# A bias added in PSUM by TensorE instead of by VectorE, in a two-layer graph network

### What is the reference?

```python
def _L0_gnn_ref(x, adj, W, a1, a2, W1, b1, W2, b2, W3, b3, W4, b4):
    Wh = jnp.einsum('nf,hfd->hnd', x, W)
    e_src = jnp.einsum('hnd,hd->hn', Wh, a1)
    e_dst = jnp.einsum('hnd,hd->hn', Wh, a2)
    e = jax.nn.leaky_relu(e_src[:, :, None] + e_dst[:, None, :], ALPHA)
    e = jnp.where(adj[None] > 0, e, NEG)
    att = jax.nn.softmax(e, axis=-1)
    h = jax.nn.elu(jnp.einsum('hnm,hmd->hnd', att, Wh))
    enc = jnp.transpose(h, (1, 0, 2)).reshape(x.shape[0], -1)
    out = jax.nn.relu(enc @ W1.T + b1)      # 512 -> 256
    out = jax.nn.relu(out @ W2.T + b2)      # 256 -> 128
    out = jax.nn.relu(out @ W3.T + b3)      # 128 -> 256
    return out @ W4.T + b4                  # 256 -> 512
...
h = jnp.maximum(_layernorm(x, axis=-1), 0.0)
x = x + _L0_gnn_ref(h, adj, ...)
h = jnp.maximum(_layernorm(x, axis=-1), 0.0)
x = x + _L1_gnn_ref(h, adj, ...)            # attention over the listed pairs
```

### What was edited?

For each tile `mlp_out` opens the PSUM bank with a product of a row of ones (1 x 128) and the row of b4 (1 x 512), and its two products add to it. `add_to_x` loses its addition of b4 in PSUM. The wait for b4's load moves from VectorE to TensorE.

```diff
@@ mlp_out(t)
                 pe.wait_ge(z3_ready, 2 * b + 2)
                 if t >= 2:
                     pe.wait_ge(x2_ready, t - 1)
+                if t == 0:
+                    pe.wait_ge(weights1_in, 16)
+                mm(bank[5 + t % 2][:], ones[0:1, :], b4_row[0:1, :], start=True, stop=False)
                 for k in range(2):
                     last = mm(bank[5 + t % 2][:], z3[:, k, u * P:(u + 1) * P], w4_sb[:, k, :],
-                              start=(k == 0), stop=(k == 1))
+                              start=False, stop=(k == 1))
                 last.then_inc(w4_summed, 1)
@@ add_to_x(t)
                 dve.wait_ge(w4_summed, t + 1)
                 if t == 0:
-                    dve.wait_ge(weights1_in, 16)
                     dve.wait_ge(x_early, 16 * GT)
-                link(v.tensor_tensor(bank[5 + t % 2][:], bank[5 + t % 2][:], b4_row[:], ALU.add))
                 v.tensor_tensor(x_all[:, t, :], bank[5 + t % 2][:], x_all[:, t, :], ALU.add).then_inc(x2_ready, 1)
```

### What did one profiled run look like?

The page is one execution under the profiler, slowest core; times in us unless marked ns, Lnnn a source line. Parts: engine busy times, 40 slices in busy tenths (PEclk is TensorE's granted clock), DMA queues, the critical chain, the costliest instruction groups (busy, mean ns, idle before and its releaser), DMA issues. The chain is left out here.

```text
span 967.3 us, 8291 instructions
## 1 busy us (share of the span) xinstructions
PE 619.0 (64%) x2112; PEld 336.9 (35%) x2112; DVE 590.7 (61%) x1575; ACT 284.8 (29%) x590; POOL 581.7 (60%) x571
## 2 busy tenths in 40 slices
PE   3888884777611334899266878794409668286763
PEld 3544442444311332555143445441204223032321
DVE  4589998899958155898437787775133444324331
ACT  4566552556300011335023425344011111101110
POOL 7888830140671477776547777714663777777772
PEclk9998896979855766999597889998659898788887
DMA  9999999899976519775537777614542666556662
GB/s 305 296 350 347 345 365 394 300 332 371 313 210 122 119 38 312 206 210 158 165 94 207 203 206 205 207 44 163 166 116 84 187 202 188 157 158 191 183 184 95
DMA packets 97381, 205.59 MB, mean 213 GB/s; under 512 B 23736, under 2 KB 25525, under 8 KB 97330
## 3 DMA queue, kind: packets, MB, share of 16 engines
q0 software_dynamic: 39008, 110.48, 39.2%
q1 hardware_dynamic: 53714, 85.89, 26.6%
q10 hardware_dynamic: 4608, 8.65, 2.5%
HBM read 183.90 MB, written 28.37 MB: 219 GB/s over the span
## 5 line engine op out<-in xcount | busy, mean ns | idle before, releaser
L1001 POOL DMA_INDIRECT arena<-table,idx_all x188 | 188.2, 1001 | 108.4 <-issue 56.0
L1373 PE MATMUL bank<-arena 128*128 128x512 f32 x312 | 164.0, 685 | 92.2 <-DMA arena<-table,idx_all 65.9
L1043 POOL DMA_INDIRECT arena<-table,idx_all x156 | 157.4, 1009 | 59.7 <-issue 43.3
L1454 DVE FIND_INDEX8 arena<-ones,arena 128x8 uint32<-128x520 f32 x256 | 177.4, 694 | 0.0
L1257 PE MATMUL bank<-arena 128*128 128x512 f32 x256 | 137.2, 685 | 32.1 <-ACT arena L1080 32.1
L1298 PE MATMUL bank<-ident,arena 128*128 128x128 f32 x752 | 94.1, 285 | 66.5 <-DVE arena L1567 66.5
L1373 PEld LDWEIGHTS bank<-arena 128*128 128x128 f32 x312 | 67.0, 222 | 189.1 <-issue 149.0
L1298 PEld LDWEIGHTS bank<-ident,arena 128*128 128x128 f32 x752 | 88.5, 148 | 86.2 <-DVE arena L1567 79.5
L961 POOL DMA_INDIRECT pair_adj<-in_adj_dram,pair_idx x80 | 102.0, 1275 | 25.4 <-issue 24.5
L1748 DVE TENSOR_TENSOR bank<-bank,x_all 128x512 f32<-128x512 f32 x32 | 22.3, 697 | 140.4 <-PE bank L1373 140.3
L1567 DVE TENSOR_TENSOR arena<-arena,bank 128x2048 f32<-128x2048 f32 (+8 forms) x32 | 105.2, 3287 | 1.1
(11 more groups left out here) (212 smaller groups left out, 831.1 us busy)
## 6 DMA issues: line engine op xcount, KB each, us to landing
arena<-in_adj_dram SPq DMA_DIRECT2D x31, 2048.0 KB, 15.7
table<-arena ACTq DMA_DIRECT2D x32, 264.0 KB
x_all<-in_x_dram SPq DMA_DIRECT2D x32, 256.0 KB, 12.4
arena<-table,idx_all POOLq DMA_INDIRECT x344, 3.7
arena<-in_adj_dram SPq DMA_DIRECT2D x2, 1024.0 KB, 6.8
score_dram<-zeros SPq DMA_DIRECT2D x8, 256.0 KB, 5.7
score_in<-score_dram SPq DMA_DIRECT2D x8, 256.0 KB, 3.4
pair_adj<-in_adj_dram,pair_idx POOLq DMA_INDIRECT x80, 6.3
```

The costliest lines, as they stand in the source:

```text
L1001: g.indirect_dma_start(ring[:, at + k, :], None, table0, bass.IndirectOffsetOnAxis(ap=idx_all[:, s, column:column + 1], axis=0), bounds_ch ...
L1043: g.indirect_dma_start(ring[:, RING1[s] + k, 0:D], None, table1, bass.IndirectOffsetOnAxis(ap=idx_all[:, s, k:k + 1], axis=0), bounds_chec ...
L1373: last = mm(bank[t % 4][:], edge_diag[t % 2][:, k, :], ring[:, RING1[t] + k, 0:D], start=(k == 0), stop=(k == caps(t) - 1))
L1454: found_at = v.max_index(found[u][:, g, :], ones8[:], adj_sb[b][:, g, :])
```

### How long did it take before?

| | |
|---|---|
| time, median of 3 runs | 969.48 us (967.25 to 971.74) |
| the profiled execution, its own time | 969.07 us |
| its span in the profile | 967.3 us |
| mean granted TensorE clock | 0.83 |
| TensorE matmuls | 619.0 us busy, 64% |
| VectorE | 590.7 us, 61% |
| GpSimd | 581.7 us, 60% |
| ScalarE | 284.8 us, 29% |

### What happened to the run time?

Slower: a run takes 1.6% more time than it did.

The changed kernel takes 984.28 us (median; 981.7 to 984.87), beside 968.37 us for the kernel before on the same chip: ratio 1.0157, 95% interval 1.0119 to 1.0194. It is slower by about 1.6%, more than the 976.5 us of the forecast and outside its range. The profiled execution has a span of 982.5 us, 15.2 us over that of before, and the same mean granted TensorE clock of 0.83.

A forecast was written before the change was run, and what follows sets the result against it. It took TensorE to bound the first stretch and the tail, GpSimd the stretch between. Its terms, 3.5 - 0.7 + 4.7 = +7.5 us, rounded down for missed idle time, gave 976.5 us, range 971 to 981.

The forecast's parts named there:

- the ring's release: Middle stage, first stretch: an aggregation frees GpSimd's next large gather into the ring of buffers; claimed 3.5 us later.
- The strongest case for the other side: First stretch and tail: VectorE paces both, about nine additions of 0.7 us come off, 963 us; faster given 0.1.
- The price of the product: Each tile's added 512-column product on TensorE: one row of weights costs as much as 128, 0.86 us.
- The first stretch: Up to about 455 us, TensorE and VectorE some 95% busy: six products, 5.2 us, less 1.7 idle, +3.5 us.
- the big tile behind the gather: Behind the large gather, VectorE then TensorE, new product hidden behind the long scaling: -0.7 us.
- The stretch bound by GpSimd: From 495 to 615 us, GpSimd issues gathers without a break: no change.
- The tail: After the gathers, TensorE nearly unbroken: eight products, 6.9 us, two VectorE waits 0.7 us shorter; stage end +4.7 us.

### Why was the prediction wrong in size and right in direction?

The forecast was 976.5 us, slower by 7.5 us; the measured change is 15.2 us in the traces, ratio 1.0157.

**The main cause, and that it is TensorE.** The kernel became slower because each of the 32 tiles has one product more on TensorE, in the two stretches that TensorE paces. The forecast said that TensorE sets the pace both before about 455 us and behind the last gathers. That held. After the change TensorE is busy for all of the 37.10 us up to the ring's release. With neither product nor addition the kernel took 965.28 us, only 4 us less than before; with the product and the addition it took as long as with the product alone (ratios 1.0153 and 1.0157). So the product, 32 times, costs about 2.2% (1.0157 / 0.994), and what VectorE saves is lost in its waits for TensorE. By the medians the product costs 12 us where it has 128 rows (977.39 - 965.28) and 7 us more where it has one. The strongest case for the other side, VectorE pacing both stretches and 963 us, falls by the same two runs.

**The price of the product, the step that failed.** The forecast took one row of weights to cost as much as 128, 0.86 us. In the changed kernel the product takes 1.05 us to the next group, and the group of three costs 2.97 us in the last tiles where three wide products take 2.57: 1.15 to 1.25 us are added to a group of 1.72, not 0.86. The trace shows the weights of the wide product behind it loaded only as that product starts, where a load otherwise starts 0.43 us ahead. With the same sum made from 128 rows (identity times the broadcast b4) the price is 0.86 us to the digit, and the kernel takes 977.39 us, which is the forecast within 1 us, though not term by term: it loses 4.1 us up to the last gather (357.5 against 353.4 us from the first), where the forecast has 2.8, and 4.4 behind it. By the medians the narrow operand made about 7 of the 15 us. In the traces it cost 2.2 us in TensorE's first stretch, of which 0.9 are left at the last gather, and 3.1 us behind the last aggregation; the 3.0 us between these two marks are mixed with TensorE's clock (below).

The Trainium skill says in "TensorEngine Tiling (Array Packing)", section "Key Properties", that changing the tiling mode drains TensorE. If a one-row operand among 128-row ones is such a change, the late weight load agrees with it; no run here shows the mode. No run varied the rows between 1 and 128, so where the step lies is open. The Trainium skill says in "TensorE: Matmul & The Clock Gate", section "Why this matters for your kernels", that a single product of 32 rows takes the same time as one of 128. Here a product of one row among wide ones cost 0.2 to 0.4 us more, and the measurement decides.

**The first stretch.** Forecast: +3.5 us at the release of the large gather, from 5.2 us for six products less 1.7 us of idle time. Measured: +5.3 us. From the first output product to the release the time grew from 45.55 to 50.25 us, by 4.7 us. Six products lie in it, as forecast; at 1.15 us each they would be 6.9 us, so 2.2 us of TensorE's gaps went into them. The subtraction was sound and a little small; what was wrong here is the price. With the product and the addition the same length is 50.25 us too, and with the 128-row product 48.01 us. The other 0.6 us lies ahead of that product, where one aggregation took 3.48 us at a granted clock of 0.53 and in the kernel before 1.97 us at full clock; no new product had run by then, so this part is not the product's doing. Forecast for the big tile behind the gather: -0.7 us; measured -0.7 (46.64 to 45.91 us between the two releases). That this is VectorE's missing addition, as the forecast had it, is not shown, and the match may be luck: with neither product nor addition the same length is 47.4 us, and with the 128-row product 47.1.

**The stretch bound by GpSimd.** Forecast: no change. From the second release to the last gather both kernels take 125.9 us, so this held to a tenth.

**The tail.** Forecast: +4.7 us. Measured, from the last gather to the last tile's statistics: 48.6 to 59.1 us, +10.5. With the 128-row product it was 53.0 us, +4.4, near the forecast partly by luck. The forecast counted eight products and took off 2.2 us for waits that vanish (6.9 - 4.7); in that trace ten lie there, 8.6 us at 0.86, and 4.2 us of waits went into them. With the addition back on VectorE for tiles 22 to 31 the tail was 48.1 us and the kernel took 972.36 us. From the last aggregation on, where the clock is full in all traces, the kernel before takes 36.1 us, the changed one 44.3 and the one with 128 rows 41.2: the narrow operand costs 3.1 us there, 0.34 us for each of nine products. The other 3.0 us between the two tails lie between the last gather and the last aggregation, 14.9 us in the changed kernel against 11.9 with 128 rows.

**The clock, not foreseen at all.** Near 611 us TensorE waits 3.5 to 4.1 us for VectorE in each of the six traces, and what it is granted behind the wait differs. In the changed kernel it is 0.50, 1.2 GHz, for the whole output group: the narrow product takes 1.98 us, and the step up to the next aggregation 9.61 us (614.75 to 624.36), 2.7 us more than before (6.91 us, granted 0.69 over the output group). Of these 2.7 us the product would have cost 1.15 at full clock as well, which leaves about 1.5 us for the clock. With the 128-row product the step ran at full clock at once, 6.08 us. With the narrow product it took 7.92 us where the addition was kept and 7.93 us where only tiles 0 to 21 had the product. So the changed kernel's slow step is not a fixed price of the narrow product. It is part of the 3.0 us above; how large a part, one profile of each kernel cannot tell.

### What carries over to other kernels?

Before work is moved to another engine, ask of each stretch which engine has gaps there: here both were about 95% busy, VectorE's 0.7 us could be returned only while it was the one waited for, and TensorE's gaps in the first stretch took up 2.2 of the product's 6.9 us. Then price the moved work in its surroundings, not by a like instruction alone: a one-row product between 128-row ones cost up to 1.25 us instead of 0.86, and the next weights were loaded only after it. Where a bias has to be added by TensorE, a full-height operand (identity times the broadcast row) was the cheaper form, though still slower here than VectorE's addition (977.39 against 969.23 us). Where the engines' loads differ by stretch, the split by tile (972.36 us) shows how much of a loss belongs to which.

### What did the runs show of the hardware?

- A float32 product of 1 x 128 weights and 512 columns between products of 128 rows took 1.05 us to the next group, and the group of three 2.87 to 2.97 us; with 128 rows 0.86 and 2.57 us. The next wide weight load started 0.43 us ahead of its product behind a wide product, and with it behind the narrow one.
- Behind a wait of 4 us (3.97) TensorE's granted clock was 0.50 for the next 5.6 us, in which the narrow product took 1.98 us instead of 1.05. Behind a like wait (3.94 us) it was 1.00 in the trace with the 128-row product, and 0.69 over 2.6 us in that of the kernel before (4.07 us).
- VectorE took an added 128 x 512 addition per tile without a change in the kernel's time that the runs resolve (ratios 1.0153 and 1.0157); it had 19.1 us of waits for TensorE in the tail.
